# Decay tables spread over later v blocks, the first block's normalisation in two pairs of tiles, and operand renewal reordered

## What was changed

- The decay tables are made four at a time behind the v blocks 4 to 7, not all behind v block 0; the sixteenth lies in `tab`, the others in `acc`, and the store to memory moves to the fifth round.
- The first v weights are loaded by the sync engine's queue, split high between the LoRA rows on ScalarE, and split low on GpSimd, not on DVE.
- The first block's statistics are turned into factors in two pairs of tiles. The first pair is normalised before the second block's LoRA rows are split, and turned before they are turned.
- In attention slot 16 and feed-forward slot 0 the next unit's sums are formed earlier. Of the fourth set of operands B21 and T2 are renewed one slot earlier than before, and the low parts of T2 and T3 are formed in slot 14, not 15. In feed-forward slot 0 of the second half, DVE's low parts of `o` come between the additions.

```diff
+LN_PAIR = 2 * 2 + ROOT_OPS + 2
-        AHEAD = {12: (B11,), 13: (B21, T3), 14: (T2,)}
-        LOW_AHEAD = {13: B11, 14: B21}
+        AHEAD = {12: (B11, B21), 13: (T3, T2)}
+        LOW_AHEAD = {13: (B11, B21), 14: (T3, T2)}
...
@@ sync
+            for x in range(KC):
+                sp.dma_start(v_raw[:, x, :], v_w[0, x]).then_inc(v_loaded_w[x], DMA)
...
-                if r == 0:
+                if r == GROUPS:
                     sp.wait_ge(tab_masked, 1)
-                    sp.dma_start(t_store.rearrange("h p n -> p h n"), tables).then_inc(tab_stored, DMA)
+                    sp.dma_start(t_store[0:HEADS - 1].rearrange("h p n -> p h n"), tables).then_inc(tab_stored, DMA)
+                    sp.dma_start(t_store[HEADS - 1], tab[:, :]).then_inc(tab_stored, DMA)
...
@@ gpsimd
             gather(0)
             gather(1)
+            for x in range(KC):
+                pool.wait_ge(v_hi_done[x], 1)
+                minus(v_lo[:, x, :], v_raw[:, x, :], v_hi[:, x, :].bitcast(F32)).then_inc(v_ready[x], 1)
             gather(2)
             gather(3)
...
@@ gpsimd slot
+                if isinstance(c.s, int) and c.s == HEADS:
+                    unit_sums(n)
                 low_unit(n, None if late["factors"] is None else lambda: late_factors(late["factors"]))
...
                 if renew is not None:
                     low_x(B22, quadrant(xraw, 1, 1), renew)
-                    unit_sums(n + 1)
...
@@ gpsimd f_slot
+                if c.first:
+                    unit_sums(c.unit + 1)
...
                     elif renew is not None:
-                        low_unit(c.unit + 1, lambda: low_x(T2, staged(renew % 2, T2), renew))
-                        low_x(T3, staged(renew % 2, T3), renew)
+                        low_unit(c.unit + 1)
                         low_x(T1, staged(renew % 2, T1), renew)
...
-                if isinstance(j, int) and half == 0 and j in LOW_AHEAD:
-                    k2 = LOW_AHEAD[j]
-                    low_x(k2, quadrant(xraw, {B11: 0, B21: 1}[k2], 0), 3)
+                if isinstance(j, int) and half == 0:
+                    for x in LOW_AHEAD.get(j, ()):
+                        low_x(x, quadrant(xraw, x, 0) if x in (B11, B21) else staged(1, x), 3)
...
@@ scalar
-            for x in range(KC):
-                act.dma_start(v_raw[:, x, :], v_w[0, x]).then_inc(v_loaded_w[x], DMA)
...
-            for x in range(KC - 1):
-                split_v(x, 0)
             for c in range(BT):
                 first_lora_rows(c)
-                if c == 0:
-                    split_v(KC - 1, 0)
+                if c:
+                    split_v(c - 1, 0)
+            normalise(0, (0, 1))
             lora_high(1)
+            split_v(KC - 1, 0)
+            xn_high(0, (0, 1))
             keep_lora_rows(1)
-            normalise(0)
-            xn_high(0)
+            normalise(0, (2, 3))
+            xn_high(0, (2, 3))
             keep_first_raw()
...
-            v_block(0)
-            act.wait_ge(exponents, 4)
-            act.wait_ge(slope_in, DMA)
-            for h in range(HEADS):
-                decay_table(h)
-            for m in range(1, 2 * GROUPS):
+            for m in range(2 * GROUPS):
                 v_block(m)
+                if m >= GROUPS:
+                    act.wait_ge(exponents, 4)
+                    act.wait_ge(slope_in, DMA)
+                    for h in range(GROUP * (m - GROUPS), GROUP * (m - GROUPS + 1)):
+                        decay_table(h)
...
@@ vector
+            def first_factors(first):
+                two, ops = slice(first, first + 2), LN_PAIR * (first // 2)
+                for c in (first, first + 1):
+                    dve.wait_ge(ln_op, ops + c - first + 1)
+                    nc.vector.bn_aggr(mv[:, c, :], stats[:, c, :]).then_inc(ln_op, 1)
+                ops += 4
+                dve.wait_ge(ln_op, ops)
+                nc.vector.tensor_scalar(var[:, two], mv[:, two, 1], LN_EPS, None, ALU.add).then_inc(ln_op, 1)
+                dve.wait_ge(ln_op, ops + 1)
+                inverse_root(rstd[:, two], newton[:, two], var[:, two], ln_op, ops + 1)
+                dve.wait_ge(ln_op, ops + 1 + ROOT_OPS)
+                nc.vector.scalar_tensor_tensor(shift[:, two], mv[:, two, 0], -1.0, rstd[:, two], ALU.mult, ALU.mult
+                                               ).then_inc(ln_op, 1)
...
-            for x in (0, 1):
-                split_v(x, 0)
             first_lora_low(0)
-            for x in (2, 3):
-                split_v(x, 0)
             for c in range(BT):
                 if c + 1 < BT:
                     first_lora_low(c + 1)
                 add_deltas(0, (TK, O, Y, A), (c,))
                 statistics_early(0, (c,))
+                if c == 1:
+                    first_factors(0)
             lora_low(1)
-            scale_and_shift(0)
+            xn_low(0, (0, 1))
+            first_factors(2)
             add_deltas(1, v_banks)
-            xn_low(0)
+            xn_low(0, (2, 3))
...
@@ vector f_slot
-                if static and half == 0 and 11 <= j < 15:
-                    x_sum_of(3, j - 10)
+                if static and half == 0:
+                    for step in {11: (1,), 12: (2, 3), 13: (4,)}.get(j, ()):
+                        x_sum_of(3, step)
...
                 add_x22(u, qq[:, 1, :])
+                if carried is carry_chunk:
+                    o_low(c.s - 1, 0)
                 add_x21(u, qq[:, 0, :])
+                if carried is carry_chunk:
+                    o_low(c.s - 1, 1)
...
                 f_multiply(c, 1)
-                o_low(c.s, 0)
-                o_low(c.s, 1)
+                if gen is None:
+                    o_low(c.s, 0)
+                    o_low(c.s, 1)
...
@@ tensor
             for c in range(BT):
                 first_lora_rows(c)
                 first_delta(c)
+            turn_xn(0, (0, 1))
             pe.wait_ge(h_ready, BT)
             turn_lora_rows(1)
             pe.wait_ge(aT_ready, BT + 1)
             deltas(v_banks)
-            turn_xn(0)
+            turn_xn(0, (2, 3))
```

More of the change, by code:

```diff
@@ L142, in build @@
         h_in, a_tok = rows[:, :, 0:D], rows[:, :, D:ROW]
-        tables = acc[:, :, :].rearrange("p t n -> p (t n)")[:, 0:HEADS * TAB].rearrange("p (h n) -> p h n", h=HEADS)
+        tables = acc[:, 0:HT, :].rearrange("p t n -> p (t n)")[:, 0:(HEADS - 1) * TAB].rearrange("p (h n) -> p h n", n=TAB)
         exponent_i = wraw[:, 0, 0:TAB].bitcast(I32)
@@ L264, in operand, with table_of, early_ln @@
             return xs_hi[:, x], xs_lo[:, x]
+        def table_of(h):
+            return tables[:, h, :] if h < HEADS - 1 else tab[:, :]
+        def early_ln(n):
+            return 2 * LN_PAIR + LN_OPS * (n - 1) if n else 0
         def late_ln(b):
-            return LN_OPS * BLOCKS + LN_LATE * b
+            return early_ln(BLOCKS) + LN_LATE * b
         def rms_roots(half):
@@ L361, in _ @@
             load_v(Slot(0, 1, 0))
-            sp.wait_ge(tab_stored, DMA)
+            sp.wait_ge(tab_stored, 2 * DMA)
             def load_table(c):
@@ L584, in _ @@
                 pool.wait_ge(tab_exp, h + 1)
-                last = nc.gpsimd.affine_select(out=tables[:, h, 0:P], in_=tables[:, h, 0:P], compare_op=ALU.is_ge,
+                last = nc.gpsimd.affine_select(out=table_of(h)[:, 0:P], in_=table_of(h)[:, 0:P], compare_op=ALU.is_ge,
                                                fill=0.0, base=0, pattern=[[1, P]], channel_multiplier=-1)
@@ L588, in _ @@
             nc.gpsimd.memset(ssq[:, :], 0.0).then_inc(ssq_zero, 1)
-            pool.wait_ge(tab_stored, DMA)
+            pool.wait_ge(tab_stored, 2 * DMA)
             nc.gpsimd.memset(acc[:, 0:HT, :], 0.0).then_inc(acc_zero, 1)
@@ L729, in keep_lora_rows, with normalise, xn_high @@
                 nc.scalar.copy(aT[:, :], (KV if n == 1 else C)[0:PARTS, :]).then_inc(aT_ready, 1)
-            def normalise(n):
-                act.wait_ge(ln_op, LN_OPS * (n + 1))
+            def normalise(n, tiles=range(BT)):
                 if n:
+                    act.wait_ge(ln_op, early_ln(n + 1))
                     act.wait_ge(xn_turned, KC * n)
-                for c in range(BT):
+                for c in tiles:
+                    if n == 0 and c % 2 == 0:
+                        act.wait_ge(ln_op, LN_PAIR * (c // 2 + 1))
                     nc.scalar.activation(xn_tok[:, c, :], h_in[:, BT * (n % 2) + c, :], ACT.Identity,
                                          scale=rstd[:, c:c + 1], bias=shift[:, c:c + 1]).then_inc(xn_ready, 1)
-            def xn_high(n):
-                for c in range(BT):
+            def xn_high(n, tiles=range(BT)):
+                for c in tiles:
                     act.wait_ge(xn_turned, BT * n + c + 1)
@@ L782, in decay_table @@
             def decay_table(h):
-                nc.scalar.activation(tables[:, h, :], exponent[:, :], ACT.Exp, scale=slope[:, h:h + 1]
```

(33 more changed lines are left out.)

## The program it belongs to

```python
h = W[ids] + (lora_A[:, ids].T @ lora_B.T) * 2.0

xn = layernorm(h)                               # eps 1e-5
q, k, v = split(silu(xn @ w_qkv.T))             # 16 heads of 128, blocks of 64 tokens
o = decayed linear attention(q, k, v, slopes)   # masked exp(-s*(i-j)) inside, a state across blocks
o = norm_w * o * rsqrt(mean(o*o) + 1e-6)
h = h + (sigmoid(xn @ w_gate.T) * o) @ w_out.T

yn = layernorm(h)
h = h + (silu(yn @ w_gate2.T) * (yn @ w_up.T)) @ w_down.T
```

## Baseline

| what | value |
|---|---|
| median of 3 runs | 1622.23 us (1620.66 to 1623.91) |
| the profiled execution | 1620.95 us, span 1619.2 us |
| TensorE (PE) busy | 1582.5 us, 98% of the span |
| VectorE (DVE) busy | 1085.3 us, 67% |
| GpSimd (POOL) busy | 993.5 us, 61% |
| ScalarE (ACT) busy | 732.4 us, 45% |

### Profiler output for the unedited kernel

One profiled execution on the slowest core, in us unless ns is written; L12 is line 12 of the kernel. 1 busy time (PEld: TensorE's weight loads), 2 busy tenths in 40 slices (PEclk: granted clock), 3 DMA queues, 4 the chain that ended last, 5 costly groups with the idle time before them and its releaser, 6 DMA issues.

```text
span 1619.2 us, 24987 instructions
## 1 busy us (share of the span) xinstructions
PE 1582.5 (98%) x8000; PEld 1326.9 (82%) x8000; DVE 1085.3 (67%) x1718; ACT 732.4 (45%) x1259; POOL 993.5 (61%) x1003
## 2 busy tenths in 40 slices
PE   6899999999999999999999999999999999999998
PEld 4678788888888888788888888887778877888887
DVE  6524125666665766666677657677998789777777
ACT  5544335444454346345545544553434444333332
POOL 4200137666766667777777666678786669655552
PEclk9999999999999999999999999999999999999999
DMA  6645532211221121222213112113121111411111
GB/s 196 206 143 157 152 111 66 67 55 60 71 62 54 65 72 62 65 95 66 83 61 98 63 52 69 61 61 132 57 98 53 56 43 46 156 58 45 52 58 65
DMA packets 97389, 133.41 MB, mean 82 GB/s; under 512 B 6128, under 2 KB 45040, under 8 KB 97312
## 3 DMA queue, kind: packets, MB, share of 16 engines
q1 hardware_dynamic: 95456, 127.05, 24.7%
q0 software_dynamic: 1280, 4.33, 0.9%
q10 hardware_dynamic: 576, 1.05, 0.2%
HBM read 100.93 MB, written 31.47 MB: 82 GB/s over the span
## 4 chain that ended last, share of the span: by engine, by line
PE 85%; POOL 6%; DVE 5%; ACT 1%; issue 1%; DMA 1%; POOLq 0%; ACTq 0%
PE bank_b L1486 7%; PE bank_b L1488 7%; PE bank_b L1487 7%; PE bank_a L1486 5%; PE bank_a L1488 5%; PE bank_a L1487 5%; PE bank_c L1488 4%; PE bank_c L1487 4%; PE bank_c L1486 4%; PE bank_st L1635 3%; PE bank_st L1487 2%; PE bank_st L1488 2%; PE bank_st L1486 2%; PE bank_kv L1486 2%; PE bank_kv L1487 2%; PE bank_kv L1488 2%
## 5 line engine op out<-in xcount | busy, mean ns | idle before, releaser
L488 POOL TENSOR_TENSOR w_lo<-wsum,w_hi 128x512 fp32r<-128x512 f32 x160 | 214.6, 1341 | 120.3 <-ACT w_hi L753 79.4
L494 POOL TENSOR_TENSOR wsum<-wraw 128x256 f32<-128x256 f32 x80 | 60.9, 761 | 284.7 <-DMA wraw<-attn_w 225.3
L488 POOL TENSOR_TENSOR w_lo<-wraw,w_hi 128x512 fp32r<-128x512 f32 (+1 forms) x160 | 165.0, 1042 | 55.4 <-ACT w_hi L758 34.1
L1486 PE MATMUL bank_b<-xs_hi,w_hi 128*128 128x512 f32 x448 | 175.6, 392 | 2.1 <-DVE u L1256 1.5
L1488 PE MATMUL bank_b<-xs_hi,w_lo 128*128 128x512 f32 x448 | 175.0, 391 | 0.0
L1487 PE MATMUL bank_b<-xs_lo,w_hi 128*128 128x512 f32 x448 | 174.7, 390 | 0.0
L867 ACT CAST o_hi<-o 128x512 fp32r<-128x512 f32 x128 | 79.0, 617 | 141.1 <-DVE o L1407 97.3
L1288 DVE TENSOR_TENSOR o_lo<-o,o_hi 128x512 fp32r<-128x512 f32 x128 | 131.1, 1035 | 2.0 <-ACT o_hi L867 1.5
L753 ACT CAST w_hi<-wsum 128x512 fp32r<-128x512 f32 x80 | 49.8, 623 | 179.3 <-POOL wsum L488 93.5
L488 POOL TENSOR_TENSOR ow_lo<-ow_raw,ow_hi 128x512 fp32r<-128x512 f32 x63 | 88.2, 1400 | 49.8 <-ACT ow_hi L775 49.8
L1486 PE MATMUL bank_c<-xs_hi,w_hi 128*128 128x512 f32 x288 | 112.4, 390 | 2.1 <-issue 1.8
(11 more groups left out here) (342 smaller groups left out, 4490.4 us busy)
## 6 DMA issues: line engine op xcount, KB each, us to landing
wraw<-attn_w SPq DMA_DIRECT2D x48, 512.0 KB, 3.7
v_store<-v_out SPq DMA_DIRECT2D x64, 256.0 KB, 2.2
v_toks<-v_store SPq DMA_DIRECT2D x32, 512.0 KB, 3.6
wraw<-ffn_w SPq DMA_DIRECT2D x32, 512.0 KB, 3.7
ow_raw<-wo SPq DMA_DIRECT2D x32, 256.0 KB, 2.6
ow_raw<-wd SPq DMA_DIRECT2D x32, 256.0 KB, 2.6
v_raw<-v_w SPq DMA_DIRECT2D x28, 256.0 KB, 4.3
tab<-t_store SPq DMA_DIRECT2D x32, 128.5 KB, 3.1
```

The source lines that it names most:

```text
L488: return nc.gpsimd.tensor_tensor(to, x, y, ALU.subtract)
L494: nc.gpsimd.tensor_tensor(wsum[:, 2, :], wraw[:, 1, 0:256], wraw[:, 1, 256:512], ALU.add).then_inc(w_sum, 1)
L1486: nc.tensor.matmul(to, w[0], x[0], start=start, stop=False, skip_group_check=True)
```

## Measured

The edit cost 0.65% of the run time.

| | before | after |
|---|---|---|
| median | 1621.77 us (1620.66 to 1623.91, 4 runs) | 1632.45 us (1631.07 to 1633.18, 4 runs) |
| span of the profiled execution | 1619.2 us | 1631.4 us |
| TensorE busy | 1582.5 us | 1586.7 us |

The ratio is 1.0065, with a 95% interval of 1.005 to 1.0079: the kernel became 10.7 us slower. The forecast was 1613.6 us.

What follows compares the result with a forecast made beforehand. The prediction took TensorE to bound the kernel, with time to come only from its idle spots and clock: 1622.2 - 6.3 - 1.7 + 2.4 - 3.0 = 1613.6 us, range 1609 to 1618.5 us.

Steps and rivals of the forecast that it cites:

- the start: Before the first v product: two dependent chains of small DVE operations put it near 27.8 us instead of 25.40, losing 2.4 us.
- the renewal of operands: Two stretches where operands are renewed, TensorE idle 1.4 and 2.9 us: earlier sums and low parts save 3 us of 4.3.
- The wait behind the first v block: Early v projections: TensorE's wait for the next LoRA rows goes when the decay tables move behind v blocks 4 to 7, 6.3 us.
- low clock: Early v projections: mean clock of 0.83 stands for at most 3.4 us of lost work; half, 1.7 us, comes back.
- way to a slower kernel: v blocks 4 to 7: four ScalarE table changes delay bank-freeing Silus, TensorE loses 16.8 us, 1630 us; little chance (slower: 0.03).

## Looking back

### Why the prediction was wrong

The main cause of the slowdown is the later store of the decay tables. Issued in the fifth round of the v stage, at 155.08 us, it delayed the first attention unit's sums and with them the Silu that frees TensorE's bank; TensorE waited 10.3 us and ran its next thirteen matmuls at half its pace, 0.43 us apart, 13 us in all. With the store alone issued a round earlier the changed kernel took 1618.86 us and not 1632.45 us. The prediction's sum has no term for this store, and two of its other terms, the start and the renewal of operands, were mis-sized.

Point by point:

- **The wait behind the first v block.** The prediction said that TensorE's wait for the next LoRA rows would go with the tables, 6.3 us, and 1.7 us of low clock with it. Between the 4th and the 8th Silu the changed kernel gained 8.0 us, and the tables' move alone, with an early store, gave 7.6 us (1613.88 against 1621.5 us). This step was right.
- **The start.** The prediction charged 2.4 us for two chains of small DVE operations in place of one, from a replay that put the first v product at 27.8 us. It came at 30.11 us, and with the store early in both the new start cost 5.7 us (1618.86 against 1613.14 us with the old one). The order of the work was as forecast: DVE ran the first chain ahead of the low LoRA part of tile 3, and the second held back tiles 2 and 3. The lengths were not. The replay went by the lengths in the kernel before, where these small operations took 0.17 us; beside GpSimd's low splits of the v weights two of them, a subtraction of two operands and a scalar addition, took 1.26 and 1.10 us, each to the end of a split. With the splits held back until the first factors were made both took under 0.2 us and the first Silu came 1.3 us earlier, counted from TensorE's first turning. Counted so, the first product was forecast at 18.0 us, came at 20.0 us, and came at 18.5 us with the splits held. The Trainium skill says in "SBUF — State Buffer", section "Who interferes with whom", that DVE and GpSimd share a pair of ports as an exclusive lock, that a DVE operation with two inputs in SBUF contends with a GpSimd operation that reads there, and that a tensor_scalar can enter the mode that takes both ports. By that rule, the trace agrees: the two ended at 14.33 and 17.01 us, the splits at 14.29 and 16.99 us.
- **The pace at the start.** The prediction had no such term. The first v products came 0.43 us apart, where TensorE's pace at a granted clock of 1.00 is 0.23 us: about ten of them in the changed kernel, where the granted clock between 30 and 34 us was 0.50, the lower of the two levels, 1.2 GHz, and about six in the run with the early store, where the row of granted clock says 1.00 in the same stretch. So the clock is shown as the cause in the first case only. From the first product to the first Silu it took 4.4 us in the kernel before, 6.4 us in the changed kernel and 5.6 us with the early store. That accounts for the difference between 6.5 us in the changed kernel's trace and 5.7 us between the medians; what decides how many products it takes was not tried.
- **The renewal of operands.** The prediction counted 3 us of 4.3 us of idle time in two stretches, where sums and low parts are formed earlier. No gain was measured: 1613.14 us with this part and 1613.88 us without it, with intervals that overlap nearly wholly, and behind the v stage 1395.3 to 1398.0 us with it and 1396.3 us without it. It counted the idle time of two stretches as if nothing else would fill it. The waits of TensorE from 1280 to 1420 us, in the kernel before:

```profile
PE bank_c L1486 <- issue: 1.8, 1, 1.8
PE bank_b L1486 <- DVE u L1256: 0.7, 1, 0.7
PE bank_a L1486 <- ACT u L780: 0.7, 1, 0.7
PE bank_o L1486 <- POOL ow_lo L488: 0.3, 1, 0.3
```

  and in the changed kernel:

```profile
PE bank_o L1521 <- POOL ow_lo L500: 2.0, 1, 2.0
PE bank_a L1521 <- ACT u L799: 1.2, 2, 0.8
PE bank_b L1521 <- DVE qq L1295: 0.8, 1, 0.8
PE bank_o L1521 <- DVE acc L1324: 0.5, 1, 0.5
```

  3.5 us of waits became 4.5 us, for other engines' work than before. Over everything from 240 us on, TensorE's waits sum to 9.8 us in both kernels. Which moved operation made which new wait was not tried.
- **The store of the tables.** This is the step that decided the sign, and the prediction has no term for it. It followed the tables to their new place on ScalarE and asked only whether the Silus beside them were late. They were (the first four tables and the two loads of the function table held ScalarE for 4.3 us, from 98.66 to 102.98 us), and it cost nothing: TensorE did not wait between 100 and 160 us. The prediction's way to a slower kernel, four such delays passed on to TensorE and 1630 us, comes near the measured time by luck, as none of them was passed on. What the prediction did not follow were the tables' consumers. Moving the tables moved their store from 60.48 us to 155.08 us, right ahead of the weights of the first attention unit in the same queue, and two things hung on it. The weights were slow behind 2 MB of store, 9.6 us to landing against 5.0 us, and GpSimd's clearing of `acc` stood in front of the sums. With the clearing alone moved behind the first unit TensorE still waited 7.1 us (1628.46 us, one run); with the weights issued ahead of the store as well, the wait was gone though the store was as late, and the kernel took 1617.48 us (one run). The Trainium skill's "DMA: Bandwidth & Descriptors", section "Queues, rings and completion order", says that each DMA engine consumes the descriptors of a queue in ring order; the traces agree, as the same load took 4.9 us to landing when it was issued ahead of the store.
- **No slack to give.** The chain from the weights over GpSimd's sums to ScalarE already made ScalarE wait 7.47 us in the kernel before, which cost nothing only because TensorE had four free banks, 11 us of products, and these were just used up: its next product began 0.05 us after the bank it needed came free. The profile's list of TensorE's waits does not show such a margin; ScalarE's does. From the 40th Silu to the first sum it took 6.2 us before and 16.9 us after, 10.7 us more, of which TensorE felt 10.3 us.

The sum. In the traces the terms are -8.0 us for the tables, +6.5 us for the start, +13.0 us for the store and +0.7 us behind the v stage, together the 12.2 us between the two profiled executions. Between the medians, each against the kernel before that was timed beside it, they are -7.8 us for the tables with the renewal (1613.14 against 1620.92 us), +5.7 us for the start and +12.7 us for the store. These close to the measured +10.7 us by the way they are taken, so that sum is no check of its own; what speaks for the terms is that each is within 1 us of its trace.

### What to carry to other kernels

When a producer is moved later, follow each of its consumers to the end: the store, what waits for the store on every engine, and what is issued behind it in the same queue. A wait on an engine that is not the bottleneck (here 7.47 us on ScalarE) can be a margin already used up, so look how long the bottleneck could go on without it. When work goes from DVE to GpSimd, look which small DVE operations will run beside it, above all in a dependent chain.

### What the runs showed of the hardware that was not expected

- A DVE operation on 128 x 16 or 128 x 2 elements took 1.26 or 1.10 us beside a GpSimd subtraction of 1.27 us, and 0.18 or 0.17 us without it. Statistics (0.69 us) and scalar_tensor_tensor from PSUM (0.69 us) kept their lengths beside such splits: with the splits held back, they ran from 17.65 and 18.70 us, where GpSimd was in its splits from 17.02 us on.
- After the 10.3 us wait TensorE's matmuls were 0.43 us apart for 5.7 us, then 0.23 us again; the granted clock was 0.50 between 176 and 180 us, and 0.69 over the stretch from 160 to 180 us. The first tile behind the wait took 5.6 us to its Silu (175.58 to 181.16 us) where a tile takes 2.8 us, which added 2.8 us to the wait.
- Two loads of ScalarE's function table around four decay tables, 1.28 us each, in four v blocks, cost TensorE nothing here, where the four banks of output gave it 11 us of room.
